# A five-stage graph kernel: the second key pass, the drain of the node pipeline and the first edge job in another order

## What was changed

Five things are moved; every instruction that computes stays.

- **Keys.** `dve_own_tiles(1)` comes behind `dve_key_table`, no longer inside it, and the key table has a semaphore of its own (`tab_put`). `COUNTED` spreads the second key set's compares over steps 2 to 7 instead of 2 to 5, the 40 look-ups go 6 to each of steps 1 to 6 and 4 to step 7, and steps 6 and 7 are written out, so the loop has three turns, not four.
- **Drain order.** In steps 20 and up DVE does the feed-forward rows and statistics first, then squares, then output statistics, and ACT takes the feed-forward root first.
- **Earlier preparation.** ACT's 20 diagonals go from step 21 to step 19, `pe_build` from step 21 to 20, `pe_boundaries` from step 22 to 21, the segment ends to step 20.
- **First job.** Job 0 of layer 0 is done in step 22: moved ahead of `c_g1`, two of its four tiles multiplied between `c_g1` and `c_g2`, two between `c_g2` and `c_o`.
- **Addresses and gathers.** `PR0`, `ZZ0`, `FT0`, `BF0`, `diag0` get other addresses in the arena; POOL gathers 12 of the 20 `V0` tiles in step 20 ahead of its stage B, and `PR0` groups 0 to 3 wait for earlier events. ACT's copies of job 1 wait for the last `C["o"]` (L743), since the second `FT0` lies over the output maps.

The diff, cut to these:

```diff
-        LOOP_START, LOOP_END = 6, NG - 6
-        COUNTED = {(1, 0): (0, 1, 14), (1, 1): (0, 14, ET), (2, 1): (1, 1, 14), (3, 1): (1, 14, 16), (4, 1): (1, 16, 18),
-                   (5, 1): (1, 18, ET)}
+        LOOP_START, LOOP_END = 8, NG - 6
+        COUNTED = {(1, 0): (0, 1, 14), (1, 1): (0, 14, ET), (2, 1): (1, 1, 8), (3, 1): (1, 8, 11), (4, 1): (1, 11, 14),
+                   (5, 1): (1, 14, 16), (6, 1): (1, 16, 18), (7, 1): (1, 18, ET)}
...
+            first_job = isinstance(s, int) and s == FIRST0
+            if first_job:
+                pe.wait_ge(NT_sb, st_.count("c_g1"))
+                pe.wait_ge(s_ext, 32)
+                pe.wait_ge(v_ext, 32)
...
+                if first_job:
+                    pe.wait_ge(T_sb, KC)
                 gate("c_g1", W_G1, x3T[:, 0, :], n1T[:, :], (0, 1))
...
+            if first_job:
+                pe.wait_ge(w0_in, 16)
+                pe.wait_ge(NR_sb, st_.count("c_o"))
+                pe.wait_ge(B_sb, 1)
+                pe_rows(pe, c, 0, range(2))
...
-                pe.wait_ge(NR_sb, st_.count("c_o"))
+                pe.wait_ge(NR_sb, st_.count("b_f", 4))
...
+            if first_job:
+                pe_rows(pe, c, 0, range(2, TG))
...
+                if first_job:
+                    pe.wait_ge(R_sb, R0 + TG)
...
-            dve_own_tiles(dve, 1)
...
-            if isinstance(s, int) and s == BUILD0:
-                act.wait_ge(rec_done, 2)
-                for t in range(ET):
-                    i = nc.scalar.activation(diag0(t // TG)[:, t % TG, :], ident[0:P, 0:P], ACT.Identity,
...
+
+            drain = isinstance(s, int) and s >= NG
+            if drain and has(s, "L"):
+                root_of_ffn()
+            if has(s, "C"):
+                root_of_squares()
+            if isinstance(s, int) and s == FIRST0:
+                act_first_job(act, c)
             if has(s, "A"):
...
                     evac("a_t", k, hT[:, k, :], func=ACT.Relu, bias=col(C_L0B1 + k))
+            if isinstance(s, int) and s == BUILD0 - 1:
+                act.wait_ge(rec_done, 2)
+                for t in range(ET):
+                    i = nc.scalar.activation(diag0(t // TG)[:, t % TG, :], ident[0:P, 0:P], ACT.Identity,
+                                             scale=RD[:, t, Q_DST:Q_DST + 1])
...
+
+            drain = isinstance(s, int) and s >= NG
+            if drain and has(s, "L"):
+                ffn_stats()
+            if has(s, "C"):
+                squares()
+            if has(s, "S"):
+                out_stats()
+            if has(s, "L") and not drain:
+                ffn_stats()
...
                 dve.wait_ge(B["z3"], 4 * nL + 4)
                 stats(B, "bn3", "ag3", "sc3", nL, 2, X3[par])
+            first_job = isinstance(s, int) and s == FIRST0
+            if first_job:
+                dve.wait_ge(*e0_p[0].full(16 * TG))
+                for j in range(2):
...
                                             ALU.mult).then_inc(C["xg"], 1)
+            if first_job:
+                for j in range(2, TG):
+                    dve_part_row(dve, c, 0, j)
...
+                if isinstance(s, int) and s == NG:
+                    pool.wait_ge(A["t"], 4 * NG)
+                    pool.wait_ge(A["p_put"], 32 * NG)
+                    pool.wait_ge(A["z_put"], 32 * NG)
+                    pool.wait_ge(rec_done, 2)
+                    pool_first_rows(pool, 0, 12)
...
+        BUILD0, ENDS0, FIRST0 = NG, NG + 1, NG + 2
...
+            return at(GR * g if g < 4 else 34249, [TG, P], P)
         ones = sb("ones", [P, P])
...
-        ZZ0 = at(16384, [ET, D], P)
-        PR0 = [at(26624 + G4 * k if k < 3 else 14336, [TG, D], P) for k in range(4)]
-        FT0 = [at(32768 + 2000 * k, [KC, GR]) for k in range(2)]
-        BF0, b1row = at(37800, [D], NB), at(37280, [D], P)
+        ZZ0 = at(22528, [ET, D], P)
+        PR0 = [at(16384 + G4 * k if k < 3 else 14336, [TG, D], P) for k in range(4)]
+        FT0 = [at(o, [KC, GR]) for o in (34249, 36400)]
+        BF0, b1row = rowv[0:NB, R_L3, :], at(32768, [D], P)
...
-            for t in range(ET):
-                gather(V0[:, t, :], x, idd[:, 1, t:t + 1], e0_x[t // TG])
-            pool.wait_ge(C["xg"], 3 * NG)
+            pool_first_rows(pool, 12, ET)
+            pool.wait_ge(B["z3"], 4 * NG)
             parts(0)
-            pool.wait_ge(C["o"], 4 * NG)
-            for g in range(1, 4):
-                parts(g)
+            parts(1)
+            pool.wait_ge(C["o"], 4 * NG - 4)
+            parts(2)
...
+        def pe_moved(pe, c, n):
+            kind, g = JOBS0[n]
+            if kind == "z":
+                pe.wait_ge(R_sb, jobs0_done("p", g))
+                pe_transpose_rows(pe, c, PR0[g % 4])
+            else:
+                for k in range(KC):
+                    pe_segment_T(pe, c, t_open(pe, c), Sx, V0x, g, k, True).then_inc(T_ps, 1)
+
+        def pe_rows(pe, c, n, tiles=range(TG)):
+            kind, g = JOBS0[n]
+            pe.wait_ge(T_sb, jobs0_moved(kind, g))
+            pe_rows_out(pe, c, [(FT0[n % 2], {"p": W1l, "z": W2r, "n": W2l}[kind])], tiles=tiles)
...
-            assert c.r == R0 and c.t == 0 and c.b == 1
-            pe.wait_ge(w0_in, 16)
-            pe.wait_ge(s_ext, 32)
-            pe.wait_ge(v_ext, 32)
+            assert c.r == R0 + TG and c.t == KC and c.b == 1
             pe.wait_ge(NT_sb, node["t"])
+            moved(1)
             pe.wait_ge(NR_sb, node["r"])
-            moved(0)
...
+        def act_first_job(act, c):
+            for k in range(KC):
+                act_evac(act, c, FT0[0][:, k, :])
...
         def act_L0(act, c):
+            act.wait_ge(C["o"], 4 * NG)
             for n, (kind, g) in enumerate(JOBS0):
+                if n == 0:
...
-                if isinstance(s, int) and s == NG:
+                if isinstance(s, int) and s == BUILD0:
+                    sp.wait_ge(R_sb, EG)
+                    sp_segment_ends(sp, Sx, Sd)
                     sp.dma_start(W1l, w_l1).then_inc(w0_in, 16)
...
+            dve_own_tiles(dve, 1)
...
-                    if 1 <= s <= 5:
-                        pool_look_up(pool, 8 * s - 8, 8 * s)
+                    if 1 <= s <= 7:
+                        pool_look_up(pool, 6 * s - 6, min(6 * s, 2 * ET))
```

More of the change, by code:

```diff
@@ L526, in act_step, with root_of_squares, root_of_ffn @@
                                          scale=rs[:, 0, j:j + 1], bias=nb[:, 0, j:j + 1]).then_inc(A["t"], 1)
-            if has(s, "C"):
+            def root_of_squares():
                 act.wait_ge(C["sqs"], 2 * nC + 2)
                 nc.scalar.activation(n1T[:, :], sq[:, 0, :], ACT.Sqrt, scale=1.0 / 3.0).then_inc(C["n1"], 1)
+            def root_of_ffn():
+                act.wait_ge(B["sc"], nL + 1)
+                nc.scalar.activation(sr[:, 1, 0, :], sr[:, 1, 0, :], ACT.Sqrt).then_inc(B["rt"], 1)
+            drain = isinstance(s, int) and s >= NG
[5 more added lines that the diff above has]
+                act_first_job(act, c)
             if has(s, "A"):
@@ L538, in act_step @@
                 hidden_rows("a_p2", 2)
-            if has(s, "L"):
-                act.wait_ge(B["sc"], nL + 1)
-                nc.scalar.activation(sr[:, 1, 0, :], sr[:, 1, 0, :], ACT.Sqrt).then_inc(B["rt"], 1)
+            if has(s, "L") and not drain:
+                root_of_ffn()
             if has(s, "B"):
@@ L646, in dve_step, with squares @@
             before = st_.count("a_p1")
-            if has(s, "C"):
+            def squares():
                 for k in range(3):
@@ L657, in dve_step, with out_stats, ffn_stats @@
                                             ALU.add).then_inc(C["sqs"], 1)
-            if has(s, "S"):
+            def out_stats():
                 dve.wait_ge(C["o"], 4 * nS + 4)
                 stats(C, "bn", "ag", "sc", nS, 3, O)
-            if has(s, "L"):
+            def ffn_stats():
                 for j in range(TG):
@@ L778, in gnn_kernel @@
         counts = sem("counts")
-        hist_in, hist_ps, key_dma, looked_up = (sem(k) for k in "digits_in histogram second_keys_in_then_table_put counts_in".split())
-        DIGITS, ONEHOT, OWN = 2, 2, (4, 4 + (ET + 1) + 4)
+        hist_in, hist_ps, tab_put, keys2_in, looked_up = (sem(k) for k in
+            "digits_in histogram table_put second_keys_in counts_in".split())
+        DIGITS, ONEHOT, OWN = 2, 2, (4, 4 + (ET + 1) + 6)
         HIST = OWN[0] + ET + 1
         RUNNING = HIST + 2
-        BEFORE = OWN[1] + ET + 2
+        BEFORE = RUNNING + 3
         TABLE = BEFORE + 1
-        COMPARED = TABLE + 2 * (ET - 1)
+        EARLIER = OWN[1] + ET + 1
+        COMPARED = EARLIER + 2 * (ET - 1)
         kfc, kci = sb("kfc", [P, 2 * ET]), sb("kci", [P, 2 * ET], I32)
@@ L1280, in sp_L0 @@
                     sp.wait_ge(x2_put, 32 * g)
-                store(sp, X2d, E, g, PR0[1], x2_put)
+                store(sp, X2d, E, g, PR0[2], x2_put)
             c.r = R0 + TG * len(JOBS0)
@@ L1339, in sp_L1, with pool_first_rows @@
```

(27 more changed lines are left out.)

38 lines of the change are left out of this document (16 added, 22 removed).

## The computation

```python
def sage_conv(x, W_l, b_l, W_r):                       # layer 0, twice, relu between
    agg = segment_sum(x[src], dst) / max(count, 1)
    return agg @ W_l.T + b_l + x @ W_r.T
def diffusion(x):                                      # layer 1
    w = edge_weight * exp(cosine(x[dst], x[src]) / s2)     # 0 on self edges in the exponent
    for _ in range(10): out = (x * b + (segment_sum(w * out[src], dst) + out) * a) / denom
def attention(h):                                      # layer 2: 8 heads, softmax over in-edges
    x = ln(h + segment_sum(attn * v[src], dst) @ Wo)
    return ln(x + relu(x @ W1 + b1) @ W2 + b2)             # width 32
def irreps(x):                                         # layer 3: 128 scalars, 128 vectors of 3
    g = silu([x0, |x1|/sqrt(3)] @ W_g1 + b_g1) @ W_g2 + b_g2
    self_x = maps(g0, x1 * g1)                             # W_nd0, W_nd1
    return maps_o(segment_sum(messages(self_x[src]), dst) + self_x) + x
for layer in (sage, diffusion, attention, irreps):
    x = layernorm(x + layer(x))
```

## Baseline

| what | value |
|---|---|
| median of 3 runs | 2794.45 us (2792.57 to 2796.85) |
| profiled execution, its own time | 2790.6 us |
| span of that execution, first to last instruction | 2788.8 us |
| PE busy | 2287.9 us (82%) |
| DVE busy | 1795.4 us (64%) |
| POOL, ACT busy | 1134.5 us (41%), 1008.8 us (36%) |
| mean granted PE clock | 0.900 |

### One profiled run, no edit

One profiled execution on the slowest core, in us unless ns is written; L12 is line 12 of the kernel. 1 busy time (PEld: TensorE's weight loads), 2 busy tenths in 40 slices (PEclk: granted clock), 3 DMA queues, 4 the chain that ended last, 5 costly groups with the idle time before them and its releaser, 6 DMA issues.

```text
span 2788.8 us, 29062 instructions
## 1 busy us (share of the span) xinstructions
PE 2287.9 (82%) x9582; PEld 1194.7 (43%) x9582; DVE 1795.4 (64%) x3856; ACT 1008.8 (36%) x1735; POOL 1134.5 (41%) x869
## 2 busy tenths in 40 slices
PE   7989999999999669997076767539999798388786
PEld 3445555555555435543031212114444554154465
DVE  7989878788878661345853343453657758648753
ACT  1345555554454531220432222231111132266553
POOL 1857463545684544400734655631220201133222
PEclk9999999999999889998578888869999698599898
DMA  6343533343433246415745556571220302222221
GB/s 218 96 117 100 141 104 118 103 119 109 117 109 104 78 118 159 131 54 177 221 116 151 140 148 171 140 213 30 57 62 19 83 2 60 75 74 80 57 57 53
DMA packets 214541, 298.54 MB, mean 107 GB/s; under 512 B 100006, under 2 KB 100501, under 8 KB 213018
## 3 DMA queue, kind: packets, MB, share of 16 engines
q1 hardware_dynamic: 108186, 213.98, 25.6%
q0 software_dynamic: 106240, 83.12, 12.1%
HBM read 171.66 MB, written 160.65 MB: 119 GB/s over the span
## 4 chain that ended last, share of the span: by engine, by line
PE 58%; DVE 17%; issue 7%; POOL 7%; DMA 6%; ACT 5%; SPq 0%; POOLq 0%; DVEq 0%; ACTq 0%
PE bank L320 9%; PE bank L1957 8%; PE bank L304 7%; PE bank L955 7%; POOL arena L1550 4%; PE bank L2553 3%; PE bank L296 3%; PE bank L935 2%; PE bank L311 2%; DMA arena<-y_table,ids 2%; POOL arena L1047 2%; PE bank L312 2%; PE bank L2436 2%; PE bank L417 2%; DVE lst L993 2%
## 5 line engine op out<-in xcount | busy, mean ns | idle before, releaser
L1047 POOL DMA_INDIRECT arena<-x_table,idd x120 | 151.2, 1260 | 640.7 <-DVE arena L2223 155.1
L1550 POOL DMA_INDIRECT arena<-y_table,ids x180 | 229.8, 1277 | 159.1 <-DMA y_table<-arena 107.0
L1957 PE MATMUL bank<-arena 128*125 128x512 f32 x640 | 292.6, 612 | 1.5 <-ACT arena L963 0.8
L304 PE MATMUL bank<-arena 128*125 128x512 f32 x640 | 284.5, 598 | 8.7 <-DMA ident<-ident_in 8.7
L1604 PE MATMUL bank<-arena 125*125 125x512 f32 x360 | 208.6, 709 | 100.5 <-DMA arena<-y_table,ids 96.2
L320 PE MATMUL bank<-arena 128*125 128x512 f32 x640 | 280.8, 596 | 10.2 <-DVE arena L480 8.4
L1778 DVE SCALAR_TENSOR_TENSOR arena<-arena,v,bank 125x512 f32<-125x512 f32 x180 | 134.3, 746 | 194.0 <-PE bank L1604 186.3
L758 POOL TENSOR_TENSOR arena<-arena,rowv 125x512 f32<-125x512 f32 x80 | 99.5, 1279 | 355.4 <-DVE arena L686 256.7
L963 ACT ACTIVATE arena<-bank 128x500 f32<-128x500 f32 (+1 forms) x210 | 114.5, 591 | 290.8 <-PE bank L935 144.7
L955 PE MATMUL bank<-arena 128*125 128x512 f32 x480 | 208.7, 592 | 0.0
L1655 ACT ACTIVATE bank<-arena 125x512 f32<-125x512 f32 x180 | 107.5, 600 | 272.1 <-DVE arena L1778 267.1
(11 more groups left out here) (402 smaller groups left out, 4397.0 us busy)
## 6 DMA issues: line engine op xcount, KB each, us to landing
y_table<-arena SPq DMA_DIRECT2D x36, 896.0 KB
p_table<-arena SPq DMA_DIRECT2D x25, 896.0 KB
z_table<-arena SPq DMA_DIRECT2D x25, 896.0 KB
x_table<-arena SPq DMA_DIRECT2D x25, 896.0 KB
arena<-x_cols SPq DMA_DIRECT2D x20, 1000.0 KB, 6.4
arena<-x SPq DMA_DIRECT2D x20, 896.0 KB
out<-arena SPq DMA_DIRECT2D x20, 896.0 KB
x_by_src<-arena SPq DMA_DIRECT2D x5, 896.0 KB
```

Of the source, the lines that this page charges most:

```text
L304: i = nc.tensor.matmul(b[0:P, :], xT[:, k, j * P:(j + 1) * P], W1r[:, k, :], start=k == 0, stop=k == KC - 1)
L1047: nc.gpsimd.indirect_dma_start(out=dst, out_offset=None, in_=table, in_offset=bass.IndirectOffsetOnAxis(ap=idx, axis=0), bounds_check=limi ...
L1550: nc.gpsimd.indirect_dma_start(out=V1[0:P, t, :], out_offset=None, in_=Yd[i % 2], in_offset=bass.IndirectOffsetOnAxis(ap=ids[:, 2, t:t + 1 ...
L1957: i = nc.tensor.matmul(b[0:P, :], fT[:, k, j * P:(j + 1) * P], W[:, k, :], start=k == 0, stop=k == KC - 1)
```

## Expected

PE bounds the node phase, so time is won only where it stands still or waits for something slow. 15.3 - 3.2 + 9.6 = 21.7 us off the 2794.45 median gives 2772.8 us, range 2759 to 2787.

## On the chip

The edit saved 0.51% of the run time.

The changed kernel took 2782.64 us (median of 9 runs, 2761.97 to 2790.45) beside 2794.33 us (9 runs) for the kernel before on the same chip. The ratio over the runs is **0.9949 of its time, 95% interval 0.9932 to 0.9967**, which is 14.3 us; the two medians lie 11.7 us apart. A second comparison, of 11 runs, gave 0.9965 (0.9948 to 0.9982), 9.8 us, with medians 12.0 apart. Forecast were 2772.8 us and 21.7 us, in a range of 2759 to 2787: faster as said and inside the range, but by about half to two thirds of the amount. The profiled execution took 2781.79 us (span 2780.0) for 2790.6.

What follows compares the result with a forecast made beforehand.

Steps and rivals of the forecast that it cites:

- The start, 15.3 us: Node steps 0 to 3: reordered and spread compares bring the first gate of step 3 (153.54 us) 15.3 us earlier.
- The 8.39 us: Start: PE's idle time before its second `a_o` product, waiting for L480, was to go.
- The wait of 2.3 us for `T` of step 0: Start: a new PE wait of some 2.3 us, subtracted from the start's gain.
- Steps 4 to 8, 3.2 us lost: Gates of steps 4 to 8: POOL's earlier adds hold DVE, costing 6.6 us for 3.4 before.
- hence 1.4: Loss taken for each of steps 5 to 8, with the 4-us delay as nearest row.
- the 4-us delay: Profile row before the change: L622 beside POOL's adds L751, a delay of 3.9 us that cost PE 0.9.
- second rival: POOL's adds cost PE 2.5 us in each of six steps; 13.3 us won in all, 2781; chance 0.17.
- first rival: DVE slips in after one POOL add (1.23 us); steps 4 to 8 lose nothing; 28.3 us, 2766; chance 0.15.
- The drain, 9.6 us: Steps 19 to 23: job 1's products begin 9.6 us sooner, with step 21 ending 3.0 us late; bounds 4 to 14.
- the rival on the adds: Steps with POOL's adds: 2.5 us lost in each of six, 13.3 us won in all, 2781; chance 0.17.
- PE waiting over 2.5 us: Sign that the forecast is wrong: PE waits over 2.5 us in steps 4 to 8.
- Step 21 ending more than 5 us late: Sign that the forecast is wrong: step 21 ends over 5 us late against the start's shift.

## Afterwards

### Why the prediction was half right

- **The start, 15.3 us.** It came to 16.2 at the first gate (153.54 to 137.34) and to 18.95 at the product behind the gates: I had not counted that the gates themselves would run at full clock (1.00 granted, 7.98 us with no wait before them; before, behind waits of 3.77 and 2.31 us, 0.74 and 10.73). The 8.39 us and the shorter product behind them came as worked out. The wait of 2.3 us for `T` of step 0 that I took off did not come (PE waited 0.16 us there); the lead was 8.9 us at the second-layer product of step 1 and 6.7 at that of step 2, where I had 6.2. The reason for the last part was incomplete: not only step 2's compares made the gate late, but POOL's adds too, which held DVE in step 3; the fewer look-ups that I booked as a loss alone took that away.
- **Steps 4 to 8, 3.2 us lost.** Here the forecast failed, at "hence 1.4": of the two rows that I had for a step hit by the adds I took the 4-us delay and its 0.9 us as the nearest. The adds came just behind the start of the squares, which is the other row (7.38 us for 1.85), with its 2.5 us. Five waits of 2.43 to 2.50 us, some 0.3 us more in each step and another 1.7 in step 7, where the gates ran at the lower clock, are the 15.4 us, for 3.9 before: 11.5 lost. The mechanism was right and the term was mis-sized; the size was that of my second rival, which I gave 0.17 and whose sixth step did not come. Back to back POOL's adds held one square through all four, 5.5 us; with a look-up between them they held an instruction for 1.4 to 1.8 us, about one add of 1.27. So the first rival, DVE slipping in after one add, falls for this kernel. The rule of the Trainium skill (SBUF — State Buffer, Who interferes with whom), that the loser of the shared port waits for the whole of the other's instruction, agrees with the second of these and not with the first: the trace decides.
- **The drain, 9.6 us.** 7.0 in the first profile, 12.0 in the second, both inside the bounds of 4 to 14; that 9.6 lies between them is in part luck, since 2.9 of the 5 us hang on PE's clock at the gates of step 22. Step by step, in the first profile: the end of step 21 came 5.8 us late against step 19, not 3.0. I had counted the wait for `b_f` and the root in step 20 and forgotten that step 21 has them once more (1.7 us); and the build, booked at nothing under PE's wait for `X3`, ended 1.9 us after DVE and ACT had `X3` ready (4.47 us of waiting for DVE inside it). Together these are 3.6 us for the 2.8 that were missing. From there to job 1's products 47.8 us, for 48.0 forecast. The working had one path where the runs show two: DVE's rows, and the boundary sums with their landing.
- **The sum.** 18.95 - 11.5 + 0.3 (steps 9 to 19) + 7.0 = 14.8 us at job 1's products, for 21.7. The range held because it reached over the rival on the adds.
- **The signs.** "PE waiting over 2.5 us" named the right place, but the waits of 2.43 to 2.50 us stayed just under it, above the 1 to 2 that would have shown the forecast right. "Step 21 ending more than 5 us late" came true with 5.8, and its 2.8 us beyond the forecast are what the drain fell short of 9.6 by in that profile.

### What to carry to other kernels

When a change shifts work on GpSimd by a few microseconds, lay its instructions that read SBUF beside VectorE's row by row and see which one they will meet: here the same four adds cost PE nothing behind the previous stage and 2.5 us a step on top of the squares. A queue's small work (here the look-ups) was best put behind the instructions that others wait for or that collide, not ahead of them. And where two rows offer a price for the same event, take the one that has the same neighbour, not the milder one.
